# Second layer of a two-layer routed network: preparation spread and rewritten, sorted rows stored before the last scale and shift, tables' products ahead of the norms, last blocks' conditions a few slots earlier

### Which function is being tuned?

```python
# 32 x 128 tokens of 128 features. Layer 0: modulated linear, attention, mixture of 16 experts' projections.
x = x + L0_ffn(L0_cond(x, cond_512, ...), ...)
# Layer 1, conditioning (the part that the change touches)
def _mlp_ln(s, W1, b1, W2, b2, g, b):
    return _ln(silu(s @ W1 + b1) @ W2 + b2, g, b)
h = _ln(_ln(x, pw_g[pathway_ids], pw_b[pathway_ids]), cp_g[ids], cp_b[ids])
t = _ln(x, tm_g[ids], tm_b[ids]);  s = _ln(x, ms_g[mask], ms_b[mask])
m = x + _mlp_ln(cond_512, mem...)[:, None, :]    # n, r alike, from cond_64 and fside
cat = concatenate([w0*h, w1*t, w2*m, w3*n, w4*r, w5*s])      # w = softmax(aw)
y = _mlp_ln(cat, int_W1, int_b1, int_W2, int_b2, int_g, int_be)   # int_g, int_be: the last scale and shift
# Layer 1, experts: 2 of 8 for each token
top_w, top_i = top_k(softmax(y @ router_w.T), 2)
out = sum over the chosen e of top_w[e] * (silu(y @ gate[e].T) * (y @ up[e].T)) @ down[e].T
x = x + out
```

### Which lines change?

- The norm of the three small networks works on all three at once where it adds the bias, and alternates its small operands between the accumulator banks (PSUM) and SBUF. The sum Wx goes from VectorE to GpSimd. The transposed shift tables `tabT` are laid out on the host and loaded by one DMA, in place of a memset and six copies. The slots of these pieces are spread by one to two slots each, and the making of the tables is spread over several slots, five instructions in each.
- The last norm's result, before scale and shift, is written straight into the rows to be sorted (`yx`); GpSimd copies it for the second choice. The transposes back from `yT` and the two ScalarE copies go away. Each sorted tile gets the scale and shift when ScalarE copies its transposed form (`tile_copied`). Router, choice, rank, place and sort come one to two slots earlier relative to the block's start.
- VectorE's products with the tables (`table_scaled`) come ahead of the norms in a slot.
- Blocks 4 to 7 start at slots 134, 142, 149, 156 in place of 136, 144, 152, 160.

```diff
-STATS1, Z1, PN, F1, F2, STATS2, TAB, Z2, F0, TAB0, MIX, H2, STATS3, Z3, YT, ROWS, COPIES, ROUTER, CHOOSE, RANK, PLACE, SORT = (
-    0, 1, 2, 2, 3, 4, 4, 5, 6, 7, 8, 9, 10, 11, 12, 13, 14, 15, 15, 16, 16, 18)
+STATS1, Z1, PN, F1, F2, STATS2, TAB, Z2, F0, TAB0, MIX, H2, STATS3, Z3, ROWS, YT, ROUTER, CHOOSE, RANK, PLACE, SORT = (
+    0, 1, 2, 2, 3, 4, 4, 5, 6, 7, 8, 9, 10, 11, 12, 12, 13, 13, 14, 14, 16)
 MAP = PLACE + 4
-COND_AT = (102, 110, 118, 126, 136, 144, 152, 160)
+COND_AT = (102, 110, 118, 126, 134, 142, 149, 156)
...
@@ PE
         def y_turned(b):
-                i = turn(y_bank(b)[:, col(j)], h2[:, j, :])
+                i = turn(y_bank(b)[:, col(j)], yx[b % 2][:, j, 0, 0:P])
-        def rows_turned(b):
-            w.wait_ge(*y_act.at(b, "y"))
-            for j in range(TILES):
-                i = turn(y_bank(b)[:, col(j)], yT[:, col(j)])
...
@@ VectorE
-        def cond_sum():
-            w.wait_ge(*mixed_act.at(0, "w5"))
-            e.tensor_tensor(Wx, W1[:, 2, :], W1[:, 3, :], ALU.add).then_inc(*cond_dve.up(0, "wx0"))
-            w.wait_ge(*cond_dve.at(0, "wx0"))
-            e.tensor_tensor(Wx, Wx, W1[:, 4, :], ALU.add).then_inc(*cond_dve.up(0, "wx"))
         def cond_norm():
-            for i in range(3):
-                e.tensor_tensor(mlp_o[:, i, :], bank[6][0:NBATCH, 128 * i:128 * i + 128], mlp_b2[i],
-                                ALU.add).then_inc(*s.up(0, f"o{i}"))
+            e.tensor_tensor(bank[6][0:NBATCH, 0:384], bank[6][0:NBATCH, 0:384], mlp_b2, ALU.add).then_inc(*s.up(0, "o"))
...
-            e.tensor_scalar(mlp_var[:, 0, :], mlp_mv[:, :, 1], 1e-5, None, ALU.add).then_inc(*s.up(0, "eps"))
-            w.wait_ge(*s.at(0, "eps"))
-            rsqrt(s, 0, "n", mlp_var[:, 0, :], *(mlp_var[:, 1 + i, :] for i in range(2)))
+            e.tensor_copy(mlp_mean, mlp_mv[:, :, 0]).then_inc(*s.up(0, "mean"))
+            for k, to in enumerate((mlp_xp, mlp_x)):
+                e.tensor_scalar(to, mlp_mv[:, :, 1], 1e-5, None, ALU.add).then_inc(*s.up(0, f"eps{k}"))
...
+            for k in range(3):
+                e.scalar_tensor_tensor(out=mlp_a, in0=mlp_y, scalar=-0.5, in1=mlp_yp, op0=ALU.mult,
+                                       op1=ALU.mult).then_inc(*s.up(0, f"a{k}"))
...
         def cond_base():
-            for k, (src, at_, width) in enumerate(((cp_bT, 0, 5), (tm_bT, 0, 5), (ms_bT, 5, 3))):
-                for o in (0, LO):
-                    e.tensor_copy(tabT[:, k, o + at_:o + at_ + width], src).then_inc(*s.up(0, f"t{n}"))
...
         def cond_tables():
             for k in range(4):
                 e.tensor_copy(tabs[0][:, k, :], raws[k]).then_inc(*s.up(0, f"hi{k}"))
+                yield True
...
-            if g == MLP + 2:
+            if g == MLP + 3:
                 cond_norm()
-            if g == MLP + 3:
-                cond_sum()
-            if g == MLP + 5:
+            if g == MLP + 7:
                 cond_base()
-            if g == MLP + 7:
+            if g == MLP + 9:
                 cond_bias()
             if g == TABLES:
-                cond_tables()
+                tables = cond_tables()
+            step(tables, 5)
...
-            finish(cond_due(g, F1, one_hot))
-            finish(norm_3, norm_2, norm_1, choice, cond_due(g, PLACE + 1, choice_weights), placing)
-            finish(cond_due(g, PN, pathway), cond_due(g, TAB, lambda b: table_scaled(b, 2)),
+            finish(cond_due(g, F1, one_hot), cond_due(g, TAB, lambda b: table_scaled(b, 2)),
                    cond_due(g, TAB + 1, lambda b: table_scaled(b, 1)),
                    cond_due(g, TAB0, lambda b: table_scaled(b, 0)))
+            finish(norm_3, norm_2, norm_1, choice, cond_due(g, PLACE + 1, choice_weights), placing)
+            finish(cond_due(g, PN, pathway))
...
@@ ScalarE
         def normalised_out(b):
             w.wait_ge(*norm3_dve.at(b, "shift"))
-            if b > 0:
-                w.wait_ge(*y_pe.at(b - 1, "turned"))
+            if b > 1:
+                w.wait_ge(rows_written[b - 2], 16 * 2 * TILES)
...
-                e.activation(h2[:, j, :], y_bank(b)[:, col(j)], ACT.Identity, scale=rstd[1][:, 2, j:j + 1],
+                e.activation(yx[b % 2][:, j, 0, 0:P], y_bank(b)[:, col(j)], ACT.Identity, scale=rstd[1][:, 2, j:j + 1],
-        def rows_copied(b):
-            for k, step in enumerate(("first", "second")):
-                e.activation(yx[b % 2][:, :, k, 0:P], tiles_of(y_bank(b)), ACT.Copy).then_inc(*y_act.up(b, step))
         def tile_copied(t):
-            e.activation(xt[t % 2], bank[0][:, 0:P], ACT.Copy).then_inc(*xs_copied.up(t, "t"))
+            e.activation(xt[t % 2], bank[0][:, 0:P], ACT.Identity, scale=pcol["int_g"], bias=pcol["int_be"]).then_inc(
+                *xs_copied.up(t, "t"))
@@ GpSimd
+        def sum_weights():
+            w.wait_ge(*mixed_act.at(0, "w5"))
+            e.tensor_tensor(Wx, W1[:, 2, :], W1[:, 3, :], ALU.add).then_inc(*prep_pool.up(0, "wx0"))
+            w.wait_ge(*prep_pool.at(0, "wx0"))
+            e.tensor_tensor(Wx, Wx, W1[:, 4, :], ALU.add).then_inc(*prep_pool.up(0, "wx"))
         def rows(b):
+            w.wait_ge(*norm3_act.at(b, "z3"))
+            e.tensor_copy(yx[b % 2][:, :, 1, 0:P], yx[b % 2][:, :, 0, 0:P]).then_inc(*rows_pool.up(b, "second"))
+            if g == MLP + 9:
+                sum_weights()
@@ SyncE
+                e.dma_start(tabT, ins["tabT"]).then_inc(loaded["tabT"], 16)
```

More of the change, by code:

```diff
@@ L207, in build @@
     aw = whole("aw", [P, 6])
-    p1 = whole("p1", [P, 1833])
+    p1 = whole("p1", [P, 1812])
     tabs_raw = whole("tabs_raw", [P, 3, P])
@@ L291, in build @@
     mlp_W2 = [p1[:, 1032 + 128 * i:1160 + 128 * i] for i in range(3)]
-    mlp_b2 = [p1[0:NBATCH, 1416 + 128 * i:1544 + 128 * i] for i in range(3)]
+    mlp_b2 = p1[0:NBATCH, 1416:1800]
     pcol = {n: p1[:, 1800 + i:1801 + i] for i, n in enumerate(
         ("int_b1", "int_g", "int_be", "b1_0", "b1_1", "b1_2", "g_0", "be_0", "g_1", "be_1", "g_2", "be_2"))}
-    cp_bT, tm_bT, ms_bT = p1[:, 1812:1817], p1[:, 1817:1822], p1[:, 1822:1825]
     pm64 = at(H, 1, "pm64", [64, 320])
@@ L303, in build @@
     mlp_st = at(H, 1, "mlp_st", [NBATCH, 3, 6])
-    mlp_mv = at(H, 1, "mlp_mv", [NBATCH, 3, 2])
-    mlp_var = at(H, 1, "mlp_var", [NBATCH, 4, 3])
+    mlp_s = at(H, 1, "mlp_s", [NBATCH, 4, 3])
+    mlp_mean, mlp_x, mlp_y, mlp_b = (mlp_s[:, i, :] for i in range(4))
+    mlp_bank = bank[6][0:NBATCH, 0:384].rearrange("p (i o) -> p i o", i=3)
+    mlp_mv = bank[6][0:NBATCH, 384:390].rearrange("p (i k) -> p i k", i=3)
+    mlp_xp, mlp_yp, mlp_a = (bank[6][0:NBATCH, 392 + 4 * i:395 + 4 * i] for i in range(3))
     mlp_T = at(H, 1, "mlp_T", [P, 3, NBATCH])
@@ L330, in build @@
     gT = [fT[0], fT[1], at(H, 1, "gT", [P, BLK])]
-    h2 = at(H, 1, "h2", [P, TILES, P])
     yT = at(H, 1, "yT", [P, BLK])
@@ L376, in build @@
     loaded = {n: semaphore("ld_" + n) for n in ("const", "p64", "p0", "x1", "p1", "tabs", "idval", "tok",
-                                                "pm64", "pm32", "p2")}
+                                                "pm64", "pm32", "tabT", "p2")}
     xT_loaded = [semaphore(f"xT_loaded{k}") for k in range(2)]
@@ L434, in build @@
     cond_pe = signal("cond_pe", "first", "second", "turned", "base", "bias")
-    cond_dve = signal("cond_dve", *numbered(("o", 3), ("bn", 3), ("ag", 3), "eps", "seed",
-                                            ("n", 9), ("z", 3), "wx0", "wx", "base", ("t", 6), "bias", ("hi", 4),
+    cond_dve = signal("cond_dve", *numbered("o", ("bn", 3), ("ag", 3), "mean", ("eps", 2), ("seed", 2),
+                                            "a0", "b0", "y0", "v0", "a1", "b1", "y1", "v1", "a2", "b2", "y2", ("z", 3),
+                                            "base", "bias", ("hi", 4),
                                             ("tmp", 4), ("lo", 4), "b2zero", "b2hi", "b2tmp", "b2lo", "marks", "filled"))
     mixed_act, cond_act = signal("mixed_act", *numbered(("w", 6))), signal("cond_act", *numbered(("h", 3), ("T", 3)))
-    tab_zeroed = signal("tab_zeroed", "tabT", "bias")
+    prep_pool = signal("prep_pool", "bias", "wx0", "wx")
     norm_dve = signal("norm_dve", *["n1" + n for n in NORM], *["n2" + n for n in NORM])
@@ L447, in build @@
     norm3_act = signal("norm3_act", *numbered(("z", 4)))
-    y_pe = signal("y_pe", "turned", "rows", "router", "rank")
-    y_act = signal("y_act", "y", "first", "second", "tanh")
-    rows_pool = signal("rows_pool", "dest")
+    y_pe = signal("y_pe", "turned", "router", "rank")
+    y_act = signal("y_act", "y", "tanh")
+    rows_pool = signal("rows_pool", "dest", "second")
     pick_dve = signal("pick_dve", *numbered("rl", ("top", 4), ("idx", 4), "diff", "pick", "chosen", "marks",
@@ L760, in cond_bias @@
         def cond_bias():
-            w.wait_ge(*cond_dve.at(0, "t5"))
+            w.wait_ge(loaded["tabT"], 16)
+            w.wait_ge(*cond_dve.at(0, "base"))
             for k, i in enumerate((0, 1, 5)):
@@ L767, in turned_1 @@
```

(107 more changed lines are left out.)

### What does the profiler show before the change?

The page is one execution under the profiler, slowest core; times in us unless marked ns, Lnnn a source line. Parts: engine busy times, 40 slices in busy tenths (PEclk is TensorE's granted clock), DMA queues, the critical chain, the costliest instruction groups (busy, mean ns, idle before and its releaser), DMA issues.

```text
span 787.5 us, 12280 instructions
## 1 busy us (share of the span) xinstructions
PE 656.4 (83%) x3092; PEld 488.2 (62%) x3092; DVE 618.7 (79%) x1776; ACT 539.5 (69%) x1531; POOL 509.3 (65%) x464
## 2 busy tenths in 40 slices
PE   2132787999999999999799999997776987989992
PEld 1020665877878778778578767775454665656661
DVE  2998988889999999999979976977679778462344
ACT  4454444677988888888468778767777677656771
POOL 3887799797796996977845334554223166677653
PEclk9999999999999999999889999999979899999996
DMA  7601586756557656576267665216012132233366
GB/s 225 226 1 55 138 183 146 181 157 143 160 135 167 135 138 166 141 138 164 79 137 195 153 142 158 81 48 228 28 45 74 45 99 61 71 85 89 89 208 200
DMA packets 91780, 100.60 MB, mean 128 GB/s; under 512 B 8496, under 2 KB 67152, under 8 KB 91584
## 3 DMA queue, kind: packets, MB, share of 16 engines
q1 hardware_dynamic: 85856, 86.71, 43.0%
q0 software_dynamic: 5856, 13.12, 5.1%
HBM read 66.36 MB, written 33.44 MB: 127 GB/s over the span
## 4 chain that ended last, share of the span: by engine, by line
PE 33%; DVE 25%; POOL 19%; issue 11%; ACT 11%; DMA 1%; SPq 0%; POOLq 0%; DVEq 0%; ACTq 0%
POOL av_l L2063 10%; POOL zl_l L2069 5%; PE bank L668 4%; PE bank L669 4%; PE bank L675 4%; PE bank L595 3%; PE bank L909 3%; ACT terms L1867 3%; POOL planes L2126 3%; DVE sc_l L1052 2%; DVE z_l L1206 2%; DVE osum_l L1093 2%; PE bank L727 2%; PE bank L729 2%; PE bank L728 2%
## 5 line engine op out<-in xcount | busy, mean ns | idle before, releaser
L2069 POOL TENSOR_TENSOR zl_l<-z_l,zh_l 128x512 fp32r<-128x512 f32 x128 | 165.0, 1292 | 100.2 <-ACT zh_l L1817 95.7
L1867 ACT ACTIVATE terms<-bank,w_out_l 128x128 f32<-128x128 f32 x512 | 165.0, 507 | 48.8 <-PE bank L729 47.2
L2063 POOL TENSOR_TENSOR av_l<-sc_l,kd_l 128x512 f32<-128x512 f32 x126 | 151.3, 1224 | 18.4 <-ACT sc_l L1759 11.1
L668 PE MATMUL bank<-zh_l,wqkvhi_l 128*128 128x512 f32 x384 | 156.8, 408 | 7.2 <-ACT zh_l L1817 5.8
L669 PE MATMUL bank<-zh_l,wqkvlo_l 128*128 128x512 f32 x384 | 154.1, 401 | 0.0
L675 PE MATMUL bank<-zl_l,wqkvhi_l 128*128 128x512 f32 x384 | 114.4, 406 | 9.8 <-POOL zl_l L2069 9.6
L2126 POOL DMA_INDIRECT planes<-res_l,dest_l x71 | 70.1, 988 | 65.7 <-ACT res_l L1984 39.5
L1817 ACT ACTIVATE zh_l<-z_l 128x512 fp32r<-128x512 f32 x128 | 85.3, 667 | 33.3 <-DVE z_l L1206 24.9
L1206 DVE TENSOR_TENSOR z_l<-bank,w_all_l 128x512 f32<-128x512 f32 x128 | 87.0, 681 | 6.9 <-POOL zl_l L2069 4.3
L668 PEld LDWEIGHTS bank<-zh_l,wqkvhi_l 128*128 128x128 f32 x384 | 73.7, 192 | 27.7 <-issue 10.6
L675 PEld LDWEIGHTS bank<-zl_l,wqkvhi_l 128*128 128x128 f32 x384 | 70.6, 190 | 32.6 <-POOL zl_l L2069 17.0
(11 more groups left out here) (302 smaller groups left out, 1445.0 us busy)
## 6 DMA issues: line engine op xcount, KB each, us to landing
w_all_l<-w_rows SPq DMA_DIRECT2D x128, 256.0 KB, 3.6
sorted<-zero_row SPq DMA_DIRECT2D x30, 585.0 KB, 7.4
xs_l<-sorted SPq DMA_DIRECT2D x71, 65.0 KB
pw_rows<-pw_row_l SPq DMA_DIRECT2D x32, 128.0 KB, 2.6
pw_l<-pw_rows SPq DMA_DIRECT2D x8, 512.0 KB, 4.0
parts_l<-planes SPq DMA_DIRECT2D x8, 512.0 KB, 4.6
w_ff_l<-in_w_ff SPq DMA_DIRECT2D x8, 384.0 KB, 6.5
xT_l<-in_xT SPq DMA_DIRECT2D x8, 256.0 KB, 3.8
```

Source lines behind the costliest of these rows:

```text
L668: e.matmul(bank[i], wqkv[0][:, k, i, :], zh[n % RING], start=k == 0, stop=False)
L1867: e.activation(terms[four // 2][:, :, n % 8], ob[:, col(i)], ACT.Copy, bias=0.0, scale=w_out[b % 2][:, j, n:n + 1]).then_inc(*out_act.up(b ...
L2063: e.tensor_tensor(dst, p, v, ALU.mult).then_inc(*av_made.up(av_count(b, n)[0], "av"))
L2069: e.tensor_tensor(zl[n % RING], z[n % 3], zh[n % RING].bitcast(F32), ALU.subtract).then_inc(*z_split.up(n, "z"))
```

### What were the times without the change?

| | us |
|---|---|
| median of three runs | 787.1 (786.39 to 791.21) |
| profiled execution, its own time | 789.33 |
| its span in the profile | 787.5 |
| PE busy | 656.4 (83%) |
| VectorE (DVE) busy | 618.7 (79%) |
| ScalarE (ACT) busy | 539.5 (69%) |
| GpSimd (POOL) busy | 509.3 (65%) |

### Faster or slower?

Slower: a run takes 2.2% more time than it did.

| | before | after |
|---|---|---|
| median, us | 789.15 (786.39 to 791.45) | 805.86 (803.83 to 808.97) |
| span of the profiled execution, us | 787.5 | 802.0 |

The ratio of after to before is 1.0223, 95% interval 1.0193 to 1.0253: about 17 us slower, where 772 us was predicted.

A forecast was written before the change was run, and what follows sets the result against it. VectorE was taken to bound the preparation, and conditioning between the tiles to stretch the tail. Gains of 7 + 7 + 3 + 2 less 4 made 15 us: 772 us predicted, range 762 to 783.

The forecast's parts named there:

- Preparation, 7 us gained: In the preparation, VectorE sheds sums, copies and a long addition: 8 us, 7 of them reaching the end.
- Table products ahead, 2 us gained: Table products ahead of the norms remove part of the PE's waits of 7.3 us, about 2 us.
- the strongest way to end slower: VectorE waits for the PE's table product before a norm, delaying the next tile's hidden product: about 803 us; slower 0.07.
- Slots freed by the earlier end, 7 us gained: In the tail, conditioning between tiles takes about 36 us, 1.15 us a slot; six slots running bare save 7 us.
- Copies and transposes gone, 3 us gained: Per block, ScalarE loses 1.08 us of copies and the PE four transposes: together some 3 us.
- Denser packing and a copy on GpSimd, 4 us lost: Remaining work is packed more densely and GpSimd, already issuing two scatters in many slots, gets a copy per block: 4 us back.

### Why was the prediction wrong?

The prediction was 772 us, faster; measured were 805.9 us, slower by 2.2%. **The main cause is the place of the table products.** In each slot of the common list VectorE now multiplies with the tables before it makes the norms. The product needs a matmul that the PE issues near the end of its work of the same slot. Ahead of the norms VectorE stands still until the PE is through; behind them the norms, some 3 us, filled that time. VectorE's waits for this matmul rose from 3.1 to 24.4 us between the slots 101 and 153, and everything behind the products came late. With only this order undone the changed kernel took 791.9 us in place of 805.9, and VectorE waited 3.1 us again; the order put alone into the kernel before made it 6.3 us slower.

**The second cause is the spreading of the tables over several slots.** It costs 8.2 us (797.7 us with the tables made in one slot). With both undone the kernel took 783.6 us, 22.3 us under the changed kernel and 5.2 us under the kernel before: the two add up, and they are more than the whole loss of 17 us.

Step by step:

- *Preparation, 7 us gained.* Right. The sum of slot 97 came 8.1 us earlier relative to that of slot 89 than before. It still led by 8.0 us at slot 153 in the kernel with both losing parts undone. An addition on 32 x 3 elements fell from 2.55 to 0.15 us, and the six small copies and two weight sums left VectorE. In the trace before, the 2.55 us addition runs from 386.14 to 388.69 us beside two GpSimd operations from 386.27 to 388.67 us: it ends as they end. The Trainium skill, SBUF — State Buffer, section "SBUF: two separate sides", says that GpSimd and some operations of VectorE share a pair of ports under an exclusive lock held for a whole instruction; the trace agrees, in that the addition ended 0.02 us after GpSimd's second operation and took 0.15 us once an operand was in PSUM, beside a like pair of GpSimd's (387.25 to 389.65 us), though it was held over two of them and not over one.
- *Spreading the tables.* The prediction gave it no term, nor a reason for leaving it out. It cost 8.2 us: making the tables in one slot had cost next to nothing, as VectorE then waits for the attention scores. Spread, the tables left 3.84 us of that wait empty and stood ahead of the products that feed the projections; the third came at 425.05 us and not at 420.15 (with the tables made in one slot).
- *Table products ahead, 2 us gained.* This step failed, in sign and in size: it measured 14.0 us lost. The prediction read it from the PE's waits for the product from 600 us on, most of which is the tiles' stretch, and for the tiles it even held: with the new order the tiles span 152.2 us, with the order undone 155.3, and in the kernel before the order alone took them from 150.6 to 148.2. It did not price the blocks ahead of the tiles, between the slots 101 and 153, where the same order lost 16.2 us in the changed kernel: VectorE waits for the PE, and the PE then waits 18.6 us for VectorE's marks of the chosen experts, before 1.1. The prediction did name VectorE's wait ahead of a norm as the strongest way to end slower, with 803 us, and gave ending slower a chance of 0.07. That 805.9 us is near it is in part luck: it had the tiles' hidden products delayed and half the gain lost, where the PE's ranks ahead of the tiles were delayed and the spread tables cost 8.2 us. What it lacked was a look at when the matmul is issued: near the end of the PE's slot.
- *Slots freed by the earlier end, 7 us gained.* Failed. Putting the old starts of blocks 4 to 7 back, which are four of the six slots, gained 1.0 us with the new order and 0.5 us with the old one, both within the noise. The prediction took the 36 us that the tiles need above their bare pace (1.63 us each, where no conditioning lies between) as a rent paid per slot. They are work and waits of the blocks: in the changed kernel the bare pace begins six to seven tiles sooner, but the first 35 intervals take 95.3 us together, before 93.9.
- *Copies and transposes gone, 3 us gained.* Nothing of it shows. With the two losing parts undone the kernel was 7.8 us early at slot 101 and 8.0 us at slot 153, so the conditioning between them gained 0.2 us, and the tiles behind took 2.7 us longer. This is the sum with the closer stages; what the removal gave by itself was not run.
- *Denser packing and a copy on GpSimd, 4 us lost.* A net loss shows, its parts do not. With both losing parts undone the tiles span 153.3 us against 150.6 before. In their first 40 us the granted clock was 0.91 and 0.88, before 1.00, and over all tiles the PE waited 5.2 us for the table product, before 1.5. In that kernel the PE sat idle for 2.77 us ahead of one table matmul, and the next pair of tile matmuls took 1.63 us in place of 1.02. With the order alone undone the same gap was 2.76 us; the granted clock was 0.50 from 628.5 to 637 us, the lower of its two levels (1.2 in place of 2.4 GHz), and the pair took 1.92 us. The Trainium skill, TensorE: Matmul & The Clock Gate, section "What's actually happening", says that the PE is throttled after it has been idle and that activity releases the throttle; the trace agrees: the clock fell in this gap, and it was 1.00 again from 640 us, with the PE busy from 628.5 us on.

The sum from the runs: -5.2 us for all that was not the order or the spreading (the trace shows 8 us won in the preparation and 2.7 us lost in the tiles), + 8.2 for the spreading, + 14.0 for the order: 17 us. The order's 14.0 is itself a loss ahead of the tiles and a smaller gain in them.

What stays open: why the order costs 14.0 us in the changed kernel and 6.3 us in the kernel before. It isn't the closer starts of the blocks (13.4 us with the old starts) nor the spreading (797.7 - 783.6 = 14.1 us without it), and with the choice of experts put ahead of the products only 3.2 us came back. The closer stages within a block are the most likely of what remains; that was not run by itself. Router, choice and ranks all came two slots earlier. For blocks that start eight slots apart, the choice now stands one slot behind the slot in which the next block's first table product and its norm stand, before three slots behind. The traces fit this: in the changed kernel all five matmuls that count ranks ahead of slot 153 waited for the marks, 2.4 to 4.8 us each, and with the order alone put into the kernel before one of five waited 3.7 us and the others at most 0.4.

### What carries over to other kernels?

An operation that waits for another engine's work of the same slot belongs behind the work that needs no such wait, however long a consumer's wait for it looks: before moving it forward, look up where in the producer's order the thing it waits for is issued. A large piece of work that stood where its engine would wait anyway cost next to nothing here, and cutting it up moved part of it to where it did cost: look first at what the engine waits for in the slots on both sides. Time above a bare pace belongs to the work that causes it, so ending that work some slots earlier did not by itself save the slots' share here.

### What did the runs show of the hardware?

- An addition on 32 x 3 elements in SBUF took 2.55 us beside two operations on GpSimd and ended 0.02 us after the second; the like with an operand in PSUM took 0.15 us beside a like pair.
- After the PE had been idle for 2.76 us, shortly behind another wait of 1.22 us, a pair of matmuls of 1.02 us took 1.92 us:

```profile
622.24 1.02 PE L905 MATMUL bank<-w_ff_l,xt_l 128*128 x2
...
628.57 0.79 PE L799 MATMUL bank<-onehot,tabs_hl_l 128*128 128x512 f32 x1 [2.76 <-DVE gT_l L1413]
629.37 1.92 PE L905 MATMUL bank<-w_ff_l,xt_l 128*128 x2
```

These are lines of the PE's timeline of the changed kernel with the table products behind the norms. The granted clock was 1.00 up to 627 us and 0.50 from 628.5 to 637 us. The wait costs once as idle time and again in the matmuls behind it.
